# A graph layer and a mixture of experts on one core: one-hots stored chunk by chunk, and no 510-column zero products inside the adjacency's batches

## The chip, the cores and the metric

The kernel runs on 1 core of one Trainium2 chip. The metric is device time in microseconds (us) of the whole program, lower is better.

## The reference

A graph layer over 625 nodes and 10,000 weighted edges is followed by a mixture of 64 experts, two per node. Cut to what matters:

```python
def gnn(x, src, dst, w, W1, b1, g1, be1, W2, b2, g2, be2, eps):
    agg = segment_sum(w[:, None] * x[src], dst, num_segments=625)
    h = (agg + (1.0 + eps[0]) * x) @ W1 + b1          # 625x256 @ 256x256
    h = batchnorm(h, g1, be1) @ W2 + b2
    return batchnorm(h, g2, be2)

def ffn(x, Wr, br, W1, b1, W2, b2):                    # 64 experts, 256 -> 512 -> 256
    top, idx = top_k(x @ Wr + br, 2)
    gates = softmax(top)
    for e in range(64):
        y = relu(x @ W1[e] + b1[e]) @ W2[e] + b2[e]
        out += combine[:, e:e + 1] * y                 # combine: gates scattered by idx
    return out

x = x + gnn(layernorm(x), ...)
x = x + ffn(layernorm(x), ...)
```

## The kernel before

The program is written by hand for five engines with semaphores between them; nothing schedules it, so the order on each engine is the order in the text.

**The adjacency.** The weighted edge sum is a product with a 625x625 matrix, which TensorE builds in PSUM (`banks`). The edges, sorted by destination, lie in 80 chunks of 125 (`EROWS`, `EP`). First, the edges' numbers are loaded as 80 rows (`edge_rows`), VectorE works out a source part and a place for each (L670 to L676), and TensorE transposes them (L987), which puts an edge on each partition. VectorE then casts the numbers to 16 bits and splits the weights into three bf16 parts (L689 to L693, `EF` and `eW` in the tile `gnn_parameters`). Ten batches of 8 chunks follow (`BATCHES`, `BATCH`). For a batch, `onehots` on VectorE makes `Q` (60 columns a chunk, L699), `LO_e` (128 columns a chunk, L702) and the three weighted parts `Qw` (L706); in all of them the 8 chunks are the innermost index, so that the columns of one chunk lie 16 bytes apart. `LO_e` and `Qw` have two buffers; `onehots(it)` waits until batch it-2 is added. On TensorE, `add_batch` first loads the 8 destinations of the chunks from `offs` into registers of its sequencer (L1021), waits for the one-hots, and issues 24 products, 8 chunks by 3 parts, each with a weight load of 128 columns and 60 moving columns (L1026), that add into PSUM at the place in the register. After each batch stand one or two products of zeros with 510 columns (L1045), which add zero; in batches 3 to 8 also a transpose of the normed x (`xn_T`, L1033) and a product with W1 (`xw_product`, L1039). These two wait for copies by ScalarE, and since a wait holds TensorE's sequencer, everything behind it in the text, the next batch's register loads too, is held with it.

**The start.** GpSimd makes the identity and number tables (L433 and L435 write `iota_q` and `iota_n`, one value repeated 8 times). TensorE runs two products to warm up (L983), the transposes (L987, L992), then clears the banks (L1000) and adds (1 + eps) on the diagonal (L1007). ScalarE casts the sources (L521) for VectorE's L674.

**The rest.** When the adjacency stands (`s_adj`, L1075), it is copied out, multiplied (L1085), normed, multiplied with W2 (L1096), normed again and layer-normed, and the router chooses two experts per node. VectorE turns each choice's slot number into two one-hots, `HI` and `LO` (L863, L866, again with the 10 choices innermost, from the table `iota_m` that GpSimd makes at L466), ten products make the token table (L1169) that the row gathers use (L479), and ten more the gate table (`HIg`, L879, L1174). Then 17 units of four experts run (L1189 to L1218), each with 4 MB of weights. The ring holds five units: SyncE's queue loads eight pairs ahead (L352, L355), the others where their memory comes free, and unit c from 5 on only when unit c-5's products have run.

## Time and profile before

| | us |
|---|---|
| median of 3 runs (lowest to highest) | 267.73 (267.31 to 267.91) |
| the profiled execution's own time | 267.63 |
| its span in the profile | 265.9 |
| TensorE busy | 231.4 (87%) |
| VectorE busy | 97.3 (37%) |
| ScalarE busy | 44.4 (17%) |
| GpSimd busy | 33.9 (13%) |
| HBM read | 75.08 MB |

The page names TensorE's products PE, its weight loads PEld, VectorE DVE, ScalarE ACT, GpSimd POOL and SyncE SP; a q behind the name is the engine's sequencer, which reads instructions, waits and works on registers. L12 is line 12 of the kernel before. TensorE being busy 87% of the span does not tell what it is busy with or what would happen with less of it: a product's row holds its whole passage, while the next one starts before it is through. So the sections below look at starts, from one to the next, and at the sequencer's own rows. TensorE's clock has two levels, 1.2 and 2.4 GHz; 1.00 in a row means that the full one was granted all the time.

### The profile page before, as it was taken

To read this page: it belongs to the slowest core of one execution; us is meant where nothing else is said; L and a number is where in the kernel's file an instruction comes from. 1 tells how busy PE (TensorE), PEld (TensorE's weight loads), DVE (VectorE), ACT (ScalarE), POOL (GpSimd) and SP (SyncE) were. 2 spreads that over 40 slices of the span, in tenths; PEclk is the share of its full clock that TensorE was granted. 3 is DMA by queue.
4 is the path that set the end of the run, shared out by engine and by line. 5 is a ranking of instruction groups with operands and counts; after the bars stand their busy time and mean duration, and the time that the engine had idled before them with its cause. 6 is when DMAs were issued, how large, how long until landed. Compare 5 with 4: busy or idle time off the path is not lost.

```text
span 265.9 us, 4470 instructions
## 1 busy us (share of the span) xinstructions
PE 231.4 (87%) x1694; PEld 156.1 (59%) x1695; DVE 97.3 (37%) x267; ACT 44.4 (17%) x97; POOL 33.9 (13%) x61
## 2 busy tenths in 40 slices
PE   5879999996987999678999999999997788689691
PEld 1658698883666989645556665555545345345250
DVE  1965525304347827612233333332224112112112
ACT  2023000103033240001222112211222022021010
POOL 8100000006010000273221111111110000000000
PEclk9985568865899897999999999999999799799797
DMA  5999999700035024359999999999999999999503
GB/s 134 302 409 407 410 409 407 288 2 0 0 109 206 4 99 160 102 147 321 367 383 410 410 407 411 409 418 409 410 410 409 409 407 410 416 411 408 207 1 99
DMA packets 21595, 76.70 MB, mean 288 GB/s; under 512 B 2340, under 2 KB 3054, under 8 KB 21573
## 3 DMA queue, kind: packets, MB, share of 16 engines
q1 hardware_dynamic: 20304, 73.26, 70.5%
q0 software_dynamic: 816, 2.23, 3.0%
q10 hardware_dynamic: 452, 0.90, 1.1%
q8 instruction: 16, 0.26, 0.4%
q14 instruction: 7, 0.05, 0.0%
HBM read 75.08 MB, written 1.30 MB: 287 GB/s over the span
## 4 chain that ended last, share of the span: by engine, by line
PE 56%; DMA 15%; SPq 13%; DVE 8%; issue 3%; ACT 3%; ACTq 0%; DVEq 0%; POOLq 0%
DMA w_ring<-in_L_ffn_W 13%; PE banks L1026 11%; PE banks L1218 8%; PE banks L1189 8%; PE banks L1208 6%; SPq L355 5%; PE banks L1085 5%; SPq L352 5%; PE banks L1039 3%; PE banks L1196 2%; PE banks L1201 2%; PE banks L1045 2%; PE banks L978 1%; SPq L384 1%; DMA xn_or_hT<-xf_rows,idx 1%
## 5 line engine op out<-in xcount | busy, mean ns | idle before, releaser
L1218 PE MATMUL banks<-adjacency,windows 128*125 128x256 f32 x170 | 46.1, 405 | 0.7 <-ACT adjacency L592 0.7
L1218 PEld LDWEIGHTS banks<-adjacency,windows 128*125 128x125 f32 x170 | 30.9, 198 | 20.2 <-issue 16.9
L897 DVE COPY edge_rows<-banks 128x512 f32<-128x512 f32 x17 | 11.8, 691 | 81.8 <-PE banks L1189 81.8
L1189 PE MATMUL banks<-w_ring,onehot_sources 128*32 128x512 f32 x224 | 28.5, 627 | 8.8 <-DMA w_ring<-in_L_ffn_W 8.3
L1026 PE MATMUL banks<-onehot_sources 125*128 125x60 bf16 x240 | 29.4, 296 | 3.2 <-issue 3.2
L1026 PEld LDWEIGHTS banks<-onehot_sources 125*128 125x128 bf16 x240 | 27.4, 147 | 7.4 <-issue 7.3
L479 POOL DMA_INDIRECT xn_or_hT<-xf_rows,idx x17 | 18.2, 1071 | 88.7 <-PE banks L1182 52.5
L1208 PE MATMUL banks<-w_ring,edge_rows 128*32 128x256 f32 x448 | 27.1, 382 | 0.7 <-ACT edge_rows L588 0.7
L588 ACT ACTIVATE edge_rows<-nT_xw 128x512 f32<-128x512 f32 x17 | 10.7, 632 | 80.7 <-DVE nT_xw L891 80.7
L1208 PEld LDWEIGHTS banks<-w_ring,edge_rows 128*32 128x32 f32 x448 | 13.3, 109 | 12.4 <-issue 5.0
L1189 PEld LDWEIGHTS banks<-w_ring,onehot_sources 128*32 128x32 f32 x224 | 6.9, 111 | 21.0 <-DMA w_ring<-in_L_ffn_W 10.7
L891 DVE TENSOR_TENSOR nT_xw<-banks,b1T 128x512 f32<-128x512 f32 x16 | 11.1, 691 | 15.9 <-PE banks L1196 15.9
L978 PE MATMUL banks<-ident 128*128 128x128 f32 x114 | 16.6, 307 | 0.0
L978 PEld LDWEIGHTS banks<-ident 128*128 128x128 f32 x114 | 15.9, 222 | 0.1
L1085 PE MATMUL banks<-adjacency,nT_xw 125*128 125x360 f32 (+1 forms) x40 | 13.7, 512 | 2.0 <-ACT adjacency L548 2.0
L1085 PEld LDWEIGHTS banks<-adjacency,nT_xw 125*128 125x128 f32 x40 | 9.0, 229 | 6.3 <-issue 2.5
L1196 PEld LDWEIGHTS banks<-ident,edge_rows 128*128 128x128 f32 x68 | 9.8, 209 | 5.0 <-DVE edge_rows L897 4.4
L1196 PE MATMUL banks<-ident,edge_rows 128*128 128x128 f32 x68 | 11.8, 297 | 0.9 <-DVE edge_rows L897 0.9
L592 ACT ACTIVATE adjacency<-banks 128x256 f32<-128x256 f32 x17 | 6.5, 383 | 36.2 <-PE banks L1208 36.2
L699 DVE TENSOR_TENSOR windows<-windows,gnn_parameters 125x480 bf16<-125x480 f16 x10 | 4.1, 406 | 20.1 <-PE banks L1026 20.1
L1201 PE MATMUL banks<-fb2s,adjacency 64*128 64x256 f32 x32 | 11.1, 428 | 0.0
L466 POOL IOTA windows<- 128x1280 f16 x1 | 4.2, 4175 | 53.3 <-PE banks L1075 53.3
(201 smaller groups left out, 248.7 us busy)
## 6 DMA issues: line engine op xcount, KB each, us to landing
w_ring<-in_L_ffn_W SPq DMA_DIRECT2D x52, 1024.0 KB, 17.9
w_ring<-in_L_ffn_W SPq DMA_DIRECT2D x8, 512.0 KB, 12.6
adjacency<-in_L_ffn_W SPq DMA_DIRECT2D x3, 1024.0 KB, 16.0
onehot_sources<-in_L_ffn_W SPq DMA_DIRECT2D x3, 1024.0 KB, 19.1
gnn_parameters<-in_L_ffn_W SPq DMA_DIRECT2D x3, 1024.0 KB, 15.6
nT_xw<-in_L_ffn_W SPq DMA_DIRECT2D x3, 1024.0 KB, 18.2
xf_rows<-xn_or_hT SPq DMA_DIRECT2D x1, 640.0 KB
xs<-in_x ACTq DMA_DIRECT2D x1, 560.0 KB
```

The costliest lines, as they stand in the source:

```text
L352: sp.dma_start(w1r(pair % (2 * RING)), f1[:, pair * 2:pair * 2 + 2, :]).then_inc(s_w1[pair // 2 % RING], 16)
L355: sp.dma_start(w2r(pair % (2 * RING)), f2[:, pair * 2:pair * 2 + 2, :]).then_inc(s_w2[pair // 2 % RING], 16)
L479: pool.indirect_dma_start(out=xg[:, s, :], out_offset=None, in_=xf_dram, in_offset=bass.IndirectOffsetOnAxis(ap=column, axis=0), bounds_ch ...
L897: dve.tensor_copy(hn[:, par, :], ps[1][:, 0:HID]).then_inc(s_hnc, 1)
L978: mm(ps[bank][:, 384:512], idt[:, :], idt[:, :], start=True, stop=True)
L1026: ins = mm(banks[:, bass.ds(place, COLS)], LO_e[:, buf, :, j], Qw[:, buf, k, :, j], start=False, stop=False, skip_group_check=True)
L1085: ins = mm(h_bank(0, o, c)[:, 0:b - a], xw[:, s, o * 128:(o + 1) * 128], AT[0:NP, s, a:b], start=(s == 0), stop=(s == NT - 1))
L1189: ins = mm(ps[1][rows, 0:HID], xgT[:, par, k, rows], w1e(slot, h)[:, k * HID:(k + 1) * HID], start=(k == 0), stop=(k == 1))
L1196: ins = pe.transpose(ps[2][:, j * 128:(j + 1) * 128], hn[:, par, j:HID:4], idt[:, :])
L1201: mm(ps[3][:, par * D:(par + 1) * D], chosen, fb2s[:, :], start=True, stop=False, skip_group_check=True)
L1208: ins = mm(ps[3][rows, par * D:(par + 1) * D], hr[:, par, j, rows], w2e(slot, h)[:, j * D:(j + 1) * D], start=False, stop=(j == 3), skip_g ...
L1218: ins = mm(total(t), pick[:, par, t, :], ys[:, par, :], start=(isinstance(c, int) and c == 0 and t % 2 == 0), stop=False, skip_group_check ...
```

## The change

All one-hots are stored with the chunk (or the choice) outside and its columns side by side: `LO_e[:, buf, j, :]`, `Qw[:, buf, k, j*COLS:(j+1)*COLS]`, `LO[:, m, :]`, `HI`, `HIt` and `HIg` likewise. The values that they are compared or multiplied with (`EF`, `eW`, `lhf`, `tok`, `gate_p`) are stored twice side by side, and VectorE's operands are written as runs of two columns. The number tables become one, `iota_c`; `iota_m` and its semaphore go. `Qw` and `HIg` are made by three instructions each instead of one, `LO` by two halves with a signal each, and the token table's products wait for their half. In the adjacency's batches the 13 zero products go. At the start, the six clears stand ahead of everything on TensorE, the two warm-up products go, VectorE casts the sources itself, and ScalarE loads its function table with a first small square root.

```diff
-        (LO_e, Qw), (w1_9, xgT) = region("onehot_sources", 2560, [
-            [([EP, 2, 128, BATCH], BF16), ([EP, 2, PARTS, COLS, BATCH], BF16)],
+        (LO_e, Qw), (w1_9, xgT) = region("onehot_sources", 2560, [
+            [([EP, 2, BATCH, 128], BF16), ([EP, 2, PARTS, BATCH * COLS], BF16)],
...
-            pool.iota(iota_q[:, :, :], pattern=[[1, COLS], [0, BATCH]], base=0, channel_multiplier=0,
-                      allow_small_or_imprecise_dtypes=True)
-            pool.iota(iota_n[:, :, :], pattern=[[1, 128], [0, BATCH]], base=0, channel_multiplier=0,
+            pool.iota(iota_c[:, :], pattern=[[1, 128]], base=0, channel_multiplier=0,
                       allow_small_or_imprecise_dtypes=True).then_inc(s_cst, 1)
...
-            pool.wait_ge(s_adj, 1)
-            pool.iota(iota_m[:, :, :], pattern=[[1, 128], [0, TOPK * NT]], base=0, channel_multiplier=0,
-                      allow_small_or_imprecise_dtypes=True).then_inc(s_im, 1)
...
+            act.wait_ge(s_zero, 1)
+            act.activation(warm[:, :], zero[0:1, 0:1], ACT.Sqrt)
             act.wait_ge(s_ed, 48)
...
-            act.activation(e_f[:, 0, :], e_src[:, :], ACT.Copy).then_inc(s_sf, 1)
...
             link(dve.tensor_reduce(lowest, e_dst[:, :], AX.X, ALU.min))
+            dve.tensor_copy(srcf, e_src[:, :])
...
-            dve.wait_ge(s_sf, 1)
...
-            link(dve.tensor_copy(eW[:, 0, :], w))
-            dve.tensor_copy(EF[:, :, :], ps[7][0:EP, 0:2 * EROWS].rearrange("p (f c) -> p f c", f=2))
-            link(dve.tensor_tensor(eR[:, :], w, eW[:, 0, :], ALU.subtract))
-            link(dve.tensor_copy(eW[:, 1, :], eR[:, :]))
-            link(dve.tensor_tensor(eW[:, 2, :], eR[:, :], eW[:, 1, :], ALU.subtract))
+            link(dve.tensor_copy(eW[:, 0, :, :], w.unsqueeze(2).to_broadcast(twice)))
+            for f in range(2):
+                dve.tensor_copy(EF[:, f, :, :], ps[7][0:EP, f * EROWS:(f + 1) * EROWS].unsqueeze(2).to_broadcast(twice))
+            link(dve.tensor_tensor(eC[:, :], w, part(0), ALU.subtract))
+            link(dve.tensor_copy(eW[:, 1, :, :], eC[:, :].unsqueeze(2).to_broadcast(twice)))
+            link(dve.tensor_tensor(eW[:, 2, :, :], eC[:, :].unsqueeze(2).to_broadcast(twice), eW[:, 1, :, :], ALU.subtract))
+            def numbers(count):
+                return iota_c[0:EP, 0:count].rearrange("p (c two) -> p c two", two=2).unsqueeze(1).to_broadcast(
+                    [EP, BATCH, count // 2, 2])
+            def spread(pairs, count):
+                return pairs.unsqueeze(2).to_broadcast([EP, BATCH, count // 2, 2])
+            def cells(t):
+                return t.rearrange("p (b c two) -> p b c two", b=BATCH, two=2)
...
-                dve.tensor_tensor(Q[:, buf, :, :], iota_q[0:EP, :, :], EF[:, 1, cols].unsqueeze(1).to_broadcast(shape),
+                dve.tensor_tensor(cells(Q[:, buf, :]), numbers(COLS), spread(EF[:, 1, cols, :], COLS),
                                   ALU.is_equal).then_inc(s_dh, 1)
...
-                dve.tensor_tensor(Qw[:, buf, :, :, :], Q[:, buf, :, :].unsqueeze(1).to_broadcast(shape),
-                                  eW[:, :, cols].unsqueeze(2).to_broadcast(shape), ALU.mult).then_inc(s_oh, 1)
+                for k in range(PARTS):
+                    ins = dve.tensor_tensor(cells(Qw[:, buf, k, :]), cells(Q[:, buf, :]),
+                                            spread(eW[:, k, cols, :], COLS), ALU.mult)
+                ins.then_inc(s_oh, 1)
...
-            dve.tensor_tensor(LO[:, :, :], iota_m[0:NP, :, :], lhf[:, 0, :].unsqueeze(1).to_broadcast([NP, 128, TOPK * NT]),
-                              ALU.is_equal).then_inc(s_lh, 1)
+            for half in range(2):
+                some = slice(half * NT, (half + 1) * NT)
+                dve.tensor_tensor(paired(LO[:, some, :]), slot_numbers(128, NT), choice_values(lhf[:, 0, some, :], 128, NT),
+                                  ALU.is_equal).then_inc(s_lh, 1)
...
+            pe.wait_ge(s_zero, 1)
+            for b in range(LAST - 1):
+                clear(b)
             pe.wait_ge(s_cst, 1)
-            for _ in range(WARM[0]):
-                mm(ps[0], idt[:, :], idt[:, :].unsqueeze(1).to_broadcast([128, 4, 128]), start=True, stop=True)
...
-                        ins = mm(banks[:, bass.ds(place, COLS)], LO_e[:, buf, :, j], Qw[:, buf, k, :, j],
+                        ins = mm(banks[:, bass.ds(place, COLS)], LO_e[:, buf, j, :], Qw[:, buf, k, j * COLS:(j + 1) * COLS],
                                  start=False, stop=False, skip_group_check=True)
...
-                for _ in range(2 if b < 3 else 1):
-                    mm(ps[0][:, 0:(STEP + WIN) * NT], zero[:, 0:128], zero[:, 0:(STEP + WIN) * NT], start=False, stop=False,
-                       skip_group_check=True)
...
-            pe.wait_ge(s_lh, 1)
             for m in range(TOPK * NT):
-                ins = mm(ps[2][:, 0:ALL_UNITS], LO[:, :, m], HIt[:, :, m], start=(m == 0), stop=(m == TOPK * NT - 1))
+                if m % NT == 0:
+                    pe.wait_ge(s_lh, m // NT + 1)
+                ins = mm(ps[2][:, 0:ALL_UNITS], LO[:, m, :], HIt[:, m, :], start=(m == 0), stop=(m == TOPK * NT - 1))
```

TensorE, from the start to the first batch, before. Lines of `ident` alone are the warm-up, of `windows_and_nodes` alone the clears, of both the diagonals:

```order
L983 MATMUL banks<-ident 128x512 [waits constants_made]
L983 MATMUL banks<-ident 128x512
L987 MATMUL banks<-ident,edge_rows 125x80 [waits edge_fields_ready,edges_loaded]
L987 MATMUL banks<-ident,edge_rows 125x80 x2
L992 MATMUL banks<-ident,dlo 1x80 [waits offsets_ready]
L992 MATMUL banks<-ident,dlo 1x80
L1000 MATMUL banks<-windows_and_nodes 128x510 [waits zeros_made]
L1000 MATMUL banks<-windows_and_nodes 128x510 x5
L1007 MATMUL banks<-ident,windows_and_nodes 128x18x5 [waits constants_made]
L1007 MATMUL banks<-ident,windows_and_nodes 128x18x5 x5
L1000 MATMUL banks<-windows_and_nodes 128x510 [waits offsets_copied]
L1007 MATMUL banks<-ident,windows_and_nodes 128x17x5
```

The clears stood between the transposes and the diagonals, with two warm-up products ahead of all. The same stretch of TensorE after the change:

```order
L1004 MATMUL banks<-windows_and_nodes 128x510 [waits zeros_made]
L1004 MATMUL banks<-windows_and_nodes 128x510 x5
L1021 MATMUL banks<-ident,edge_rows 125x80 [waits edge_fields_ready,edges_loaded,constants_made]
L1021 MATMUL banks<-ident,edge_rows 125x80 x2
L1026 MATMUL banks<-ident,dlo 1x80 [waits offsets_ready]
L1026 MATMUL banks<-ident,dlo 1x80
L1011 MATMUL banks<-ident,windows_and_nodes 128x18x5 [waits constants_made]
L1011 MATMUL banks<-ident,windows_and_nodes 128x18x5 x5
L1004 MATMUL banks<-windows_and_nodes 128x510 [waits offsets_copied]
L1011 MATMUL banks<-ident,windows_and_nodes 128x17x5
```

The six clears now run before the edges are there, and the diagonals come right behind the transposes. TensorE between two batches, with the end of one and the start of the next, before (TENSOR_LOAD and the 16 ISA rows bring 8 destinations into registers, L1026 ISA puts one into a product's address):

```order
L1026 MATMUL banks<-onehot_sources 128x60 x3
L1045 MATMUL banks<-windows_and_nodes 128x510
L1039 MATMUL banks<-gnn_parameters,nT_xw 125x256 [waits normed_transpose_copied]
L1039 MATMUL banks<-gnn_parameters,nT_xw 125x256
L1033 MATMUL banks<-ident,xn_or_hT 128x125 [waits normed_ready,xw_copied]
L1033 MATMUL banks<-ident,xn_or_hT 128x125
L1021 TENSOR_LOAD offs
L1021 ISA x16
L1026 ISA [waits onehots_ready]
```

A zero product stood ahead of the product with W1; the register work is the last thing before the next batch. The same place after:

```order
L1045 MATMUL banks<-onehot_sources 128x60 x3
L1058 MATMUL banks<-gnn_parameters,nT_xw 125x256 [waits normed_transpose_copied]
L1058 MATMUL banks<-gnn_parameters,nT_xw 125x256
L1052 MATMUL banks<-ident,xn_or_hT 128x125 [waits normed_ready,xw_copied]
L1052 MATMUL banks<-ident,xn_or_hT 128x125
L1040 TENSOR_LOAD offs
L1040 ISA x16
L1045 ISA [waits onehots_ready]
```

Only the zero product is gone; the 17 register rows stay where they were.

## Rows read from the trace of the kernel before

**Rows 1.** Busy by stretch; columns: engines with instructions, TensorE clock, DMA share, GB/s

```profile
15.80:32.00 16.20, 15.20 (x105) 11.93 (x105) 7.86 (x24) 4.38 (x8) 0.00 (x0) 0.55 1.03 409
32.00:56.60 24.60, 23.76 (x154) 21.12 (x155) 8.08 (x13) 2.80 (x9) 0.00 (x0) 0.78 0.80 319
62.60:69.50 6.90, 6.90 (x14) 4.25 (x15) 1.37 (x5) 0.00 (x0) 2.25 (x1) 0.57 0.00 0
69.50:76.30 6.80, 6.80 (x28) 5.09 (x27) 2.46 (x11) 1.41 (x3) 0.00 (x0) 1.00 0.00 0
118.20:248.00 129.80, 117.70 (x1030) 68.19 (x1030) 37.72 (x67) 22.27 (x48) 16.87 (x25) 0.97 1.02 398
```

**Rows 2.** Chain of waits, first and last batches; columns: start us, us, what

```profile
14.39 1.42 issue
15.81 2.94 PE banks L1026 x24
18.75 0.85 PE banks L1045 x2
19.82 2.94 PE banks L1026 x24
...
32.05 2.95 PE banks L1026 x24
...
35.42 1.71 PE banks L1039 x4
37.13 0.42 PE banks L1033 x2
...
56.77 2.73 PE banks L1026 x24
...
60.64 1.85 ACT adjacency L548 x4
```

**Rows 3.** TensorE's sequencer at L1021, 16.6 to 19.75; durations ns, starts us

```profile
L1021 PEldq FUSED_REGOPS  x8: 146/146/151, 17.4 to 19.4; - x8
...
L1021 PEldq TENSOR_LOAD <-offs x1: 615/615/615, 16.8 to 16.8; - x1
```

**Rows 4.** The sequencer at L1026, 15.6 to 16.62 us

```profile
L1026 PEldq FUSED_REGOPS  x8: 37/37/47, 15.7 to 16.5; - x8
```

**Rows 5.** Timeline of the start; columns: start us, us, engine, what, idle before

```profile
6.77 0.28 DVE L674 TENSOR_TENSOR edge_rows<-edge_rows 80x125 f32<-80x125 f32 x1 [2.04 <-ACT edge_rows L521]
...
7.27 0.28 DVE L676 SCALAR_TENSOR_TENSOR edge_rows<-edge_rows 80x125 f32<-80x125 f32 x1
...
8.62 0.24 DVE L689 CAST gnn_parameters<-banks 125x80 bf16<-125x80 f32 x1 [0.23 <-PE banks L987]
...
9.91 0.41 DVE L699 TENSOR_TENSOR windows<-windows,gnn_parameters 125x480 bf16<-125x480 f16 x1
...
10.24 0.68 DVE L702 TENSOR_TENSOR onehot_sources<-windows,gnn_parameters 125x1024 bf16<-125x1024 f16 x1
...
10.84 0.90 DVE L706 TENSOR_TENSOR onehot_sources<-windows,gnn_parameters 125x1440 bf16<-125x1440 bf16 x1
...
11.22 2.71 PE L1007 MATMUL banks<-ident,windows_and_nodes 125*128 125x90 f32 x12
...
12.21 0.24 DVE L718 TENSOR_SCALAR flags<-w,span 1x53 int32<-1x53 f32 x1
```

**Rows 6.** Timeline of the router's end, 100 to 117 us

```profile
100.36 0.83 DVE L827 TENSOR_TENSOR edge_rows<-iota_c,ixf 125x640 f32<-125x640 f16 x1
...
108.81 0.82 DVE L866 TENSOR_TENSOR edge_rows<-windows,lhf 125x1280 f16<-125x1280 f16 x1
...
109.68 0.79 PE L1169 MATMUL banks<-edge_rows 125*128 125x26 f16 x10 [1.92 <-DVE edge_rows L866]
...
112.00 1.66 PE L1174 MATMUL banks<-windows,edge_rows 125*128 125x78 bf16 x10 [0.33 <-DVE windows L879]
...
115.21 0.48 PE L1182 MATMUL banks<-ident,xn_or_hT 128*128 128x128 f32 x2 [0.44 <-DMA xn_or_hT<-xf_rows,idx]
```

95 lines of the change are left out of this document (48 added, 47 removed).

## The prediction

> **What bounds the kernel now.** I read the views in this order: busy time by stretch, the chain of waits, the rows of TensorE's own sequencer, and last the timeline where an edit touches it.
>
> Busy time by stretch, from the end. From 118.2 us, where the first unit's products free the ring and the refills begin, until 248 us the DMA engines are busy all the time, at 398 GB/s in the mean [rows 1]. TensorE looks nearly as busy there, but the weights still to come are a fixed amount at a fixed rate. So the second half neither shrinks nor grows, and it begins when the first unit runs: whatever the first 118 us lose, the end loses too, one to one. The change touches none of these loads. What it gives must come from three places on the way to the first unit: the start, the ten batches, and the token table.
>
> In the batches the busy view misleads. 16.2 us from 15.8 on hold 15.2 us of TensorE work [rows 1], and the chain of waits counts a batch as 2.94 us of L1026 and 0.85 us of two zero products [rows 2]. Who believes that takes out the 13 zero products, halves the strided ones, and finds 18 us. But between the end of the zero products (18.75 + 0.85 = 19.60) and the next batch (19.82) are 0.2 us without work, and the first batch comes after 1.42 us of "issue" [rows 2]. That asks for the sequencer's rows. There, batch 0 is eight address updates from 15.7 to 16.5 with the 24 products issued between them [rows 4], one TENSOR_LOAD at 16.8 of 0.615 us, and eight rounds of register work that begin from 17.4 to 19.4, 0.29 us apart, so are through at 19.7 [rows 3]; batch 1's first product starts at 19.82 [rows 2]. That fills the whole 4.01 us from batch 0 to batch 1, while the array has work for 3.8. **The sequencer, not the array, sets the period of the first batches**, and the zero products lie in the array's spare time.
>
> From batch 4 on, the array adds the product with W1 and a transpose: 2.95 + 0.43 + 1.71 + 0.42 = 5.51 us at 1.2 GHz [rows 2], above the sequencer (one zero product is half of the 0.85). The full clock is granted for about half of that stretch (0.78 in the mean) [rows 1], and the five periods from 32.05 to 56.77 take 24.7 us, 4.94 each [rows 2].
>
> **The change, part by part.** The sum is made against the profiled execution's own 267.63 us, which is 0.10 under the median of the runs shown.
>
> *Start.* Today VectorE idles for 2.04 us up to 6.77, for ScalarE's cast [rows 5]. Its own cast goes into that gap: with about 0.15 us more for it, L674 starts at 4.9, and the edge fields are ready at 5.7 rather than 7.55, 1.85 earlier. TensorE is free then: six clears of 0.43 [rows 2] are 2.6 us from about 1.3 on. Behind the transposes the casts cost more, by one instruction and by 160 instead of 80 elements in four of them. From L689 to L699 is 8.62 to 9.91, 1.29 us now [rows 5]; I add 0.4, somewhat over one row of 0.24. In the one-hots, L699 to L702 is 0.33 us for 480 elements, so three instructions of 480 in place of L706's 0.90 take 0.33 + 0.33 + 0.41 = 1.07, 0.17 more [rows 5]. Sum: 1.85 - 0.4 - 0.17 = **1.3 us earlier** at L718, whose end at 12.45 releases the register loads. The diagonals (2.71 us [rows 5]) start about 7.2 and end at 9.9, under L718's new end of 11.2; if they ended later they would still lie beside the first register loads, some 3 us of them.
>
> *Zero products in batches 0 to 3.* They vanish from an array that waits anyway. What the sequencer saves is their issue: it lies between 16.5 and 16.8 together with the last three products' [rows 3, 4], and I give it 0.07 us in each of three batches. **0.2 us**; ends 0 and 0.8 (the 0.2 us gaps and more closing).
>
> *The strided products.* In L1026's 2.94 us the last product takes some 0.3, which leaves (2.94 - 0.3) / 23 = 115 ns from one to the next. The row is 2.94 at 15.81 and 2.73 at 56.77 [rows 2], the same at half clock but for a neighbour's overlap. Spacing goes with the moving columns: 78 strided ones in L1174 need (1.66 - 0.33) / 9 = 148 ns, 26 in L1169, with the same strided weights, (0.79 - 0.22) / 9 = 63 ns [rows 6], at full clock both. So the moving operand is the slow one, and the weights cost no more than 63 ns at 2.4 GHz. I take 60 ns at 2.4 GHz. At 1.2 GHz the bounds are 60 (all regained) and 115 (nothing); if weights bind there, twice the 63 of the full clock lies at the upper end, so I take 110. A batch's 24 products are then 2.64 us at half clock and 1.44 at full. In batches 0 to 3 all of this is hidden below the sequencer's 3.95: it is worth nothing there.
>
> The Trainium skill, "TensorE: Matmul & The Clock Gate", section "LDWEIGHTS (loading the stationary operand)", gives a weight load as its columns over 1.2 GHz, 107 ns for 128 whatever the clock. The 63 ns of L1169 contradict it at full clock. By the page, a batch would be 24 x 107 = 2.57 us at both clocks, and the sum would be smaller by some 0.1 us, at the last batch.
>
> From batch 4 on, at half clock: 2.64 + 1.71 + 0.42 = 4.77 us in the array; in the sequencer 3.95 plus the issue of six fp32 products and their waits, which I put at 0.65, 4.6. At full clock the array needs under 3, and 4.6 stands. Half and half gives 4.7, against 4.94; the fifth, without a transpose, 0.1 less. 5 x 0.24 + 0.1 = **1.3 us**. Ends: 1.7 (4.6 throughout) and -0.3 (nothing from the layout, half clock throughout: 2.95 + 1.71 + 0.42 = 5.08 in four periods, 4.66 in the fifth). TensorE's sequencer waits there for ScalarE's copies of the last transpose, with the next batch's register loads behind it. It asks only after the 24 products' issue, 0.9 us [rows 4], which covers the two copies; I cost them at nothing. Without that cover each would come in, in four batches.
>
> *Last batch.* From its start to the copies is 56.77 to 60.64 [rows 2]. One zero product (0.43) goes, and 24 x 5 ns: **0.5 us**; ends 0.4 and 1.6 (full clock).
>
> *Token table.* LO's 1280 elements take 0.82 us, so each half 0.49, the second 0.41 behind the first: 0.08 more. Five of the ten products now run beside the second half, 5 x 0.06 = 0.3 less [rows 6]. **0.2 us**; the low end is below, with VectorE's rate.
>
> *Hidden, at no price.* GpSimd's table of slot numbers was wanted only at L863, over 40 us behind it. The gate table's three instructions cost 0.15 us more; the gather that releases L1182 at 115.21 hides it, 1.5 us behind L1174's end at 113.66 [rows 6]; if that cover were gone, 0.15. ScalarE's table load moves ahead of its first work.
>
> *VectorE's rate.* The sum needs VectorE to keep its rate with operands in runs of two. Rows give both ends: 1440 against 480 elements are 0.49 us apart, 0.51 ns an element [rows 5]; L827, whose second operand is a 4-byte one repeated, needs 0.83 us for 640, 1.04 ns an element over the same 0.16 [rows 6]. No row has runs of two; all its operands are 2-byte ones side by side as L699's are, so I take the fast one. The slow one is a rival below.
>
> The Trainium skill, "Advanced Engine Details and Errata", section "2x-1p Requirements", asks for 16-bit data, 4-byte alignment and unit step in the most-minor dimension. Pairs meet that, which is the case of the sum; no row here shows it for runs of two.
>
> Sum: 1.3 + 0.2 + 1.3 + 0.5 + 0.2 = 3.5 us, so 267.63 - 3.5 = **264.1 us**.
>
> **The rivals.**
>
> *The array was the bound after all.* Then 13 zero products of 0.43 (5.5 us) and 240 x 55 ns (13.2 us) go: 267.6 - 18.7, **249 us**. For it speaks the chain's share; against it the register rows, which fill the period.
>
> *VectorE falls to the slow rate.* 480 elements are then 0.58 us from start to start and 1024 1.15; one-hots of batch 0 take 0.58 + 1.15 + 0.58 + 0.58 + 0.66 = 3.55 us instead of 2.0, +1.5 at the start. At the token table +0.75, and the 0.2 are gone. In the batches 3.55 still fits under the sequencer's 4, with two buffers. 3.5 - 2.5 = 1.0 gained: **266.6 us**.
>
> *The clock turns kind.* L1085 starts at 62.6 and gets half the clock for most of 6.9 us: 14 products there, 28 in the next 6.8 [rows 1]. If the full clock comes 3 us sooner, 1.5 us more are gained: **262.6 us**; as much again if another stretch at half clock falls away.
>
> *The clock turns against it: slower than before.* With the zero products gone the array idles for a third or more of each early batch and comes to L1085 with less work behind it. Its price: the 6.8 us from 69.5 on at 1.00 [rows 1] would take twice that, 264.1 + 6.8 = **270.9 us**; it decides the sign once more than 3.5 us of work at full clock runs at half. Against it: L1085 is uninterrupted work and begins at half clock already. The Trainium skill, "TensorE: Matmul & The Clock Gate", section "HAM oscillation — how this bites in real kernels", says that gaps in TensorE's work bring the lower clock back; it is the rule that speaks against this change. The trace agrees in part: even with the zero products the first batches ran at 0.55.
>
> **How the numbers follow.** Main forecast, 263.3 to 265.3: 0.55. Kind clock, 260.8 to 263.3: 0.14. Slow VectorE, or nothing from the layout at half clock, 265.3 to 267.0: 0.17. Array-bound, near 249: 0.03. Clock against it, 266.5 to 271: 0.07. No effect at all: 0.04. The likeliest gives 264.1. The range reaches into the cases beside it until under 0.2 is left out: 261.6 to 266.4. Faster by over 0.2% (0.5 us, about what a measurement of this kernel can tell from no change) is all below 267.2: 0.89. Within it: 0.05, slower: 0.06.
>
> **What would show it.** Batches 0 to 3 start 3.9 to 4.0 us apart, with over 1 us in each in which the array is idle while the register work is as dense as now. The products are 60 ns apart at full clock and about 110 at half. The first batch starts at 14.5. Periods are 4.6 to 4.8 from batch 4 on. 480 elements still take about 0.41 us. The refills begin at about 114.7, and all behind them keeps its length. I am wrong if batches come closer than 3.8 us apart (the sequencer wasn't the bound), if 480 elements take over 0.6 us (VectorE's rate), or if L1085's 40 products take much other than 13.7 us (the clock).

## The result, and the profile after

The changed kernel takes 258.53 us in the median (258.25 to 260.18, four runs), the kernel before 267.82 (267.31 to 268.69) beside it: a ratio of 0.966, 95% interval 0.961 to 0.971. That is 9.3 us where 3.5 were forecast, and below the range. Here and below a time is the median over all executions of a kernel, while a ratio (with its 95% interval in brackets) leaves out those that took over 1.5% longer than its fastest. The profiled execution is 258.25 us with a span of 256.4, against 267.63 and 265.9; the 9.4 us between these two are what has to be accounted for.

First the chain of waits of the changed kernel, columns as in [rows 2]. L1045 is the strided product that was L1026, L1058 the product with W1 (L1039), L1052 the transpose (L1033), L1101 the adjacency product (L1085).

```profile
14.64 1.41 PE banks L1045 x24
...
18.55 1.41 PE banks L1045 x24
...
30.61 1.39 PE banks L1045 x24
32.01 1.86 PE banks L1058 x4
33.87 0.42 PE banks L1052 x2
34.29 0.36 issue
34.65 1.41 PE banks L1045 x24
...
50.13 0.74 issue
50.88 1.10 PE banks L1045 x24
...
53.31 1.85 ACT adjacency L540 x4
```

A batch's 24 products take 1.41 us, not 2.94 [rows 2]. Batch 0 starts 1.17 us earlier than 15.81. Batches 0 to 3 keep nearly their old distance (14.64, 18.55, then 22.61, 26.58, 30.61), and from batch 4 on the distance stays the same, 4.02 to 4.09 us, where it was 4.90 in the mean (five periods in the 24.51 us from batch 4's first product at 32.05 to batch 9's at 56.56). Between batches the array now waits ("issue").

Busy time by stretch, changed kernel, columns as in [rows 1]: batches 0 to 3, batches 4 to 8, the first and the second part of L1101, the refills.

```profile
14.60:30.60 16.00, 6.08 (x98) 5.25 (x98) 9.38 (x32) 3.25 (x7) 0.00 (x0) 1.00 1.03 409
30.60:50.90 20.30, 15.66 (x149) 12.17 (x150) 7.87 (x20) 3.00 (x9) 0.00 (x0) 0.83 1.02 408
55.20:61.90 6.70, 6.65 (x15) 4.18 (x16) 1.45 (x5) 0.00 (x0) 0.00 (x0) 0.60 0.00 0
61.90:68.60 6.70, 6.70 (x28) 5.02 (x27) 2.46 (x11) 1.41 (x3) 0.00 (x0) 1.00 0.00 0
112.00:240.00 128.00, 119.11 (x1030) 68.93 (x1030) 37.59 (x67) 22.29 (x48) 15.09 (x24) 0.96 1.01 397
```

In the first stretch 15.20 us of TensorE work [rows 1] have become 6.08, and the stretch is 0.2 us shorter: there the array did not set the time. (The clock of 1.00 there is not a reading, since the trace has no clock record before 36.65 us; the distance of the products tells more, (1.41 - 0.25) / 23 = 50 ns, which is 60 columns at 1.2 GHz.) The adjacency product meets the same clock as before, and its 40 products take 13.40 us where they took 13.73. The refills run at 397 GB/s as before at 398.

TensorE's sequencer in the changed kernel, 15.4 to 18.5 us, which answers to [rows 3]:

```profile
L1040 PEldq FUSED_REGOPS  x8: 146/146/151, 16.2 to 18.1; - x8
L1040 PEldq SEQ_ASSERT  x8: 18/18/18, 16.4 to 18.4; - x8
L1040 PEldq TENSOR_LOAD <-offs x1: 627/627/627, 15.5 to 15.5; - x1
```

TENSOR_LOAD, then eight rounds 0.28 us apart, each with an assertion, through at 18.4; batch 1 starts at 18.55. The register work is the same as before and as dense. Batch 4 shows what changed. The sequencer in the kernel before, last address update and TENSOR_LOAD, and ScalarE's copy for which the product with W1 waits:

```profile
L1026 PEldq FUSED_REGOPS  x8: 37/37/42, 32.0 to 32.8; - x8
...
L1021 PEldq TENSOR_LOAD <-offs x1: 587/587/587, 33.6 to 33.6; - x1
...
31.78 0.38 ACT L539 ACTIVATE nT_xw<-banks 128x250 f32<-128x250 f32 x1 [7.59 <-PE banks L1033]
```

And in the changed kernel:

```profile
L1045 PEldq FUSED_REGOPS  x8: 37/37/42, 30.5 to 31.3; - x8
...
L1040 PEldq TENSOR_LOAD <-offs x1: 594/594/594, 31.5 to 31.5; - x1
```

Before, 0.8 us pass between the two; after, 0.14 (31.34 to 31.48). In both the program has the last address's products, the product with W1 and a transpose in between, before also one zero product. The wait of batch 4 is not for ScalarE: its copy is through at 32.16, before the last address update. In batches 4 to 8 of the kernel before 0.5 to 1.2 us pass between the two, in those of the changed kernel 0.11 to 0.24. While the array is behind, the issue behind it is held back; when the array keeps up, that wait is gone. By what means the sequencer is held, no row shows.

The start and the router's end in the timeline of the changed kernel (columns as in [rows 5]):

```profile
6.91 0.33 DVE L686 CAST gnn_parameters<-banks 125x160 bf16<-125x160 f32 x1 [0.16 <-PE banks L1021]
...
8.64 0.41 DVE L708 TENSOR_TENSOR windows<-iota_c,gnn_parameters 125x480 bf16<-125x480 f16 x1
8.97 0.68 DVE L710 TENSOR_TENSOR onehot_sources<-iota_c,gnn_parameters 125x1024 bf16<-125x1024 f16 x1
...
11.08 0.24 DVE L727 TENSOR_SCALAR flags<-w,span 1x53 int32<-1x53 f32 x1
...
100.98 0.89 DVE L885 TENSOR_TENSOR edge_rows<-iota_c,lhf 125x640 f16<-125x640 f16 x2
101.53 0.69 PE L1186 MATMUL banks<-edge_rows 125*128 125x26 f16 x10 [1.60 <-DVE edge_rows L885]
...
107.31 0.48 PE L1199 MATMUL banks<-ident,xn_or_hT 128*128 128x128 f32 x2 [1.69 <-DMA xn_or_hT<-xf_rows,idx]
```

VectorE keeps its rate with operands in runs of two: 480 elements in 0.41 us and 1024 in 0.68, the durations of [rows 5]. From L686 to L708 are 1.73 us in place of 1.29, L727 begins at 11.08 instead of 12.21, and the token table's two halves take 0.89 us in place of 0.82 while L1186 takes 0.69 instead of 0.79 [rows 6].

Cut at the starts of stages, the difference of the spans (9.5 us) is:

| piece | before | after | gained | forecast |
|---|---|---|---|---|
| start of batch 0 | 15.81 | 14.64 | 1.17 | 1.3 |
| batches 0 to 3 | 16.24 | 15.97 | 0.27 | 0.2 |
| batches 4 to 8 | 24.51 | 20.26 | 4.25 | 1.3 |
| last batch to adjacency product | 6.02 | 4.37 | 1.65 | 0.5 |
| adjacency product to first unit's transpose (115.21, 107.31) | 52.63 | 52.06 | 0.57 | 0.2 |
| from there to the last unit's first product (248.42, 240.34) | 133.2 | 133.0 | 0.2 | 0 |
| from there to the end of the span | 17.5 | 16.1 | 1.4 | 0 |

### The profile page after: what moved, and what is told of

It is laid out like the page before. It is cut to its first block, busy times and chain, and to the rows that moved or that the text cites. A ratio compares the mean times of both kernels' runs of the same rounds, so it can differ in the third digit from the quotient of the medians.

```text
span 256.4 us, 4455 instructions
## 1 busy us (share of the span) xinstructions
PE 207.8 (81%) x1677; PEld 135.2 (53%) x1678; DVE 99.7 (39%) x292; ACT 43.0 (17%) x96; POOL 27.2 (11%) x58
## 4 chain that ended last, share of the span: by engine, by line
PE 51%; DVE 16%; SPq 15%; DMA 8%; issue 6%; ACT 2%; DVEq 0%; POOLq 0%; ACTq 0%
PE banks L1235 10%; PE banks L1225 9%; PE banks L1206 8%; SPq L354 7%; SPq L351 6%; DMA w_ring<-in_L_ffn_W 6%; PE banks L1101 5%; PE banks L1045 5%; DVE onehot_sources L714 3%; PE banks L1213 2%; PE banks L1218 2%; PE banks L1058 2%; DVE onehot_sources L710 2%; DMA xn_or_hT<-xf_rows,idx 1%; PE banks L999 1%
## 5 line engine op out<-in xcount | busy, mean ns | idle before, releaser
L1235 PEld LDWEIGHTS banks<-adjacency,windows 128*125 128x125 f32 x170 | 30.4, 195 | 19.1 <-issue 15.9
L1206 PE MATMUL banks<-w_ring,onehot_sources 128*32 128x512 f32 x224 | 29.8, 653 | 7.1 <-DMA w_ring<-in_L_ffn_W 6.6
L1225 PE MATMUL banks<-w_ring,edge_rows 128*32 128x256 f32 x448 | 28.8, 400 | 0.7 <-ACT edge_rows L580 0.7
L470 POOL DMA_INDIRECT xn_or_hT<-xf_rows,idx x17 | 18.2, 1068 | 90.2 <-PE banks L1199 55.1
L1045 PE MATMUL banks<-onehot_sources 125*128 125x60 bf16 x240 | 13.2, 225 | 16.8 <-DVE onehot_sources L714 12.9
L1045 PEld LDWEIGHTS banks<-onehot_sources 125*128 125x128 bf16 x240 | 11.8, 119 | 19.8 <-issue 19.8
L1225 PEld LDWEIGHTS banks<-w_ring,edge_rows 128*32 128x32 f32 x448 | 13.9, 113 | 13.1 <-issue 6.1
L999 PE MATMUL banks<-ident 128*128 128x128 f32 x114 | 15.7, 296 | 0.0
L1101 PE MATMUL banks<-adjacency,nT_xw 125*128 125x360 f32 (+1 forms) x40 | 13.4, 502 | 2.0 <-ACT adjacency L540 2.0
L999 PEld LDWEIGHTS banks<-ident 128*128 128x128 f32 x114 | 14.9, 210 | 0.2
L462 POOL COPY adjacency<-ident 64x128 f32<-64x128 f32 x16 | 4.4, 282 | 79.9 <-PE banks L1101 62.2
L1101 PEld LDWEIGHTS banks<-adjacency,nT_xw 125*128 125x128 f32 x40 | 8.9, 225 | 6.2 <-issue 2.1
L714 DVE TENSOR_TENSOR onehot_sources<-windows,gnn_parameters 125x480 bf16<-125x480 bf16 x30 | 10.4, 401 | 0.0
## 6 DMA issues: line engine op xcount, KB each, us to landing
w_ring<-in_L_ffn_W SPq DMA_DIRECT2D x52, 1024.0 KB, 18.5
```

Of the source, the lines that this page charges most:

```text
L470: pool.indirect_dma_start(out=xg[:, s, :], out_offset=None, in_=xf_dram, in_offset=bass.IndirectOffsetOnAxis(ap=column, axis=0), bounds_ch ...
L714: ins = dve.tensor_tensor(cells(Qw[:, buf, k, :]), cells(Q[:, buf, :]), spread(eW[:, k, cols, :], COLS), ALU.mult)
L999: mm(ps[bank][:, 384:512], idt[:, :], idt[:, :], start=True, stop=True)
L1045: ins = mm(banks[:, bass.ds(place, COLS)], LO_e[:, buf, j, :], Qw[:, buf, k, j * COLS:(j + 1) * COLS], start=False, stop=False, skip_group ...
L1101: ins = mm(h_bank(0, o, c)[:, 0:b - a], xw[:, s, o * 128:(o + 1) * 128], AT[0:NP, s, a:b], start=(s == 0), stop=(s == NT - 1))
L1206: ins = mm(ps[1][rows, 0:HID], xgT[:, par, k, rows], w1e(slot, h)[:, k * HID:(k + 1) * HID], start=(k == 0), stop=(k == 1))
```

## The experiments

The theory: at the batches' start the sequencer sets the period, and the contiguous moving operand is what took the array out of the way from batch 4 on; the zero products matter only while the array is behind. The main rival: the array bound everything, the zero products among it. A second question is the 1.6 us behind the first unit.

### The zero products, one way and the other

The kernel before, without its 13 zero products:

```
-                for _ in range(2 if b < 3 else 1):
-                    mm(ps[0][:, 0:(STEP + WIN) * NT], zero[:, 0:128], ...)
```

> The kernel before, with the 13 zero products taken out and nothing else; they add zero. Theory (the gain came from the moving columns side by side, and the array alone was the bound from batch 4 on): products stay 115 ns apart, batches 0 to 3 stay 3.9 to 4.0 us apart, batches 4 to 8 come down by about 0.4 us each and the last by 0.4: 2.5 us gained, 265.2 us. Rival (the zero products, with what they keep from the sequencer and the clock, were the gain): 6 us or more gained, 261 us or less.

Measured: 267.26 us, ratio 0.9945 (0.990 to 0.999). Timeline of TensorE:

```profile
31.46 2.94 PE L1026 MATMUL banks<-onehot_sources 125*128 125x60 bf16 x24 [0.66 <-issue]
```

The products are as far apart as ever, batches 0 to 3 keep their 4 us with a microsecond of idle array in each, and the adjacency product starts at 60.16, 2.4 us earlier, as expected. The total missed its expectation by 2 us, because the first unit begins only 0.85 us earlier. Busy by stretch says where: the first 10.2 us of the router's stage in this kernel (it starts at 89.05),

```profile
89.00:99.20 10.20, 10.12 (x49) 8.74 (x50) 2.43 (x18) 3.67 (x8) 0.00 (x0) 0.62 0.15 64
```

and the first 10.2 us of the same stage in the kernel before (it starts at 92.52):

```profile
92.50:102.70 10.20, 10.15 (x62) 9.20 (x63) 4.46 (x24) 4.13 (x10) 0.00 (x0) 0.83 0.34 134
```

49 products against 62, at a clock of 0.62 against 0.83. How long this stage runs at half clock differs from run to run, also between kernels that are the same up to its end: the longest stretch at half clock is 3.4 us in the changed kernel's two profiles, 10.2 or 13.7 in those of others. From the end of the adjacency product to the first unit's transpose are 38.7 to 39.1 us with 3.4, and 41.2 to 41.5 with 10.2. That is worth some 2.5 us and explains most of the spread of totals below, so I compare starts of stages there.

The zero products put back into the changed kernel:

```
+                for _ in range(2 if b < 3 else 1):
+                    mm(ps[0][:, 0:(STEP + WIN) * NT], zero[:, 0:128], ...)
```

> The kernel after, with the 13 zero products put back where they were. Theory: hidden in batches 0 to 3; from batch 4 on the array has 1.4 + 0.4 + 1.9 + 0.4 = 4.1 us of work at half clock against the sequencer's 4.05, so near nothing, and 0.4 at the last batch: 0.5 to 1 us slower than the kernel after, 259.3 us. Rival (the zero products were the gain): 5 us or more slower, 263 us or more.

Measured: 258.39 us, 0.964 (0.959 to 0.968): no difference from the changed kernel, where 0.5 to 1 us more were expected. Batches start as in it, from 14.70 to 50.94, and the adjacency product at 55.20. With contiguous operands the zero products cost nothing up to there, and nothing that the total shows.

### The layout alone

I first wrote and read one operand 16 bytes apart in the changed kernel. The moving one:

```
-                    ins = dve.tensor_tensor(cells(Qw[:, buf, k, :]), ...
+                    ins = dve.tensor_tensor(Qw[:, buf, k, :].rearrange("p (c two b) -> p b c two", ...), ...
-   Qw[:, buf, k, j * COLS:(j + 1) * COLS]
+   Qw[:, buf, k, j:COLS * BATCH:BATCH]
```

> The kernel after, with only Qw, the moving operand of the batches' products, stored 16 bytes apart again (VectorE writes it so, TensorE reads it so); LO_e stays side by side. Theory (the moving columns' stride was the cost): 115 ns from product to product, 2.9 us a batch, batches 4 to 8 above 4.6 us: 4 to 6 us slower than the kernel after, 263.5 us. Rival (the weight load's stride was the cost): 52 ns, 258.5 us.

And the weights (`LO_e`), in the same way:

> The kernel after, with only LO_e, the weights of the batches' products, stored 16 bytes apart again; Qw stays side by side. Theory (moving columns): 50 to 60 ns from product to product, periods 4.05 us, 258.5 us within 0.5. Rival (weights): 115 ns from product to product, 4 us or more slower.

Measured: 296.69 us (ratio 1.104, 1.097 to 1.111) and 279.07 (1.039, 1.032 to 1.045). Both totals say nothing on TensorE, since VectorE became the bound. Its rows, first the kernel with the strided moving operand, then that with the strided weights:

```profile
L714 DVE TENSOR_TENSOR onehot_sources<-windows,gnn_parameters x30: 2257/2522/2547, 9.7 to 82.7; 125x480 bf16<-125x480 bf16 x30
```

```profile
L710 DVE TENSOR_TENSOR onehot_sources<-iota_c,gnn_parameters x10: 4680/4754/4784, 9.1 to 65.3; 125x1024 bf16<-125x1024 f16 x10
```

480 elements written 16 bytes apart take 2.5 us instead of 0.4, 1024 take 4.75 instead of 0.68. The spacing of the products is still to be read there: 108 ns with the moving operand strided, 61 to 62 with the weights.

To have the reads alone, two more kernels keep the writes contiguous and let only TensorE read 16 bytes apart, so the one-hots are read in a wrong order and the adjacency has other values:

```
-   Qw[:, buf, k, j * COLS:(j + 1) * COLS]
+   Qw[:, buf, k, j:COLS * BATCH:BATCH]
```

> The kernel after, with only TensorE's reading of the moving operand changed: Qw is written side by side as after, and its 60 columns are read 16 bytes apart as before. The columns read are then those of other chunks, so the adjacency's values are wrong; the work and its sizes are the same. Theory (stride of the moving operand is what the layout took away): about 108 ns from product to product as in e3, batches 0 to 3 still 4.0 us apart, 4.5 to 4.9 from batch 4, the register load held back behind the products' issue as before, L1101 starts 3 to 5 us later than after. Rival (weights): 52 ns and no change.

> The kernel after, with only TensorE's reading of the weights changed: LO_e is written side by side and its 128 columns are read 16 bytes apart; the adjacency's values are wrong, the work the same. Theory: 62 ns from product to product as in e4, periods 4.05 us, L1101 starts within 0.5 us of after. Rival: 100 ns or more, and 3 us or more later.

Timeline of TensorE with the moving operand strided:

```profile
30.70 2.77 PE L1045 MATMUL banks<-onehot_sources 125*128 125x60 bf16 x24 [0.84 <-issue]
35.49 2.80 PE L1045 MATMUL banks<-onehot_sources 125*128 125x60 bf16 x24
```

With the weights strided:

```profile
30.68 1.69 PE L1045 MATMUL banks<-onehot_sources 125*128 125x60 bf16 x24 [1.90 <-DVE onehot_sources L714]
```

Moving operand strided: some 108 ns, the first four periods still 4.0 us, then 4.2 to 4.8 with TENSOR_LOAD held back again (36.0 to 36.8), and the adjacency product 3.1 us later than in the changed kernel; 3 to 5 were expected. Its total (297.82) can't be compared, since other values send tokens to other experts and more work is run behind. Weights strided: 61 to 62 ns, batches as in the changed kernel, adjacency product 0.08 us later, 259.86 us (0.971, 0.964 to 0.977; its values are others too, so I rest nothing on the total). So the moving operand is the slow one. It does not carry the whole gain from batch 4 on, though. From batch 4's first product to the adjacency product are 30.5 us in the kernel before, 28.7 without its zero products, 27.6 with only the moving operand read strided, and 24.6 in the changed kernel. Of the 5.9 us, then, about 1.8 are the zero products (which cost nothing once the operands are contiguous), about 1.1 the weights' stride on top of a strided moving operand (115 ns against 108), and 3.0 the moving operand. The full clock does not come in the same batches of these four, so the parts are rough.

### The start

Only the order of the start is undone: ScalarE casts the sources, the warm-up products come before the clears.

```
+            act.activation(e_f[:, 0, :], e_src[:, :], ACT.Copy).then_inc(s_sf, 1)
-            dve.tensor_copy(srcf, e_src[:, :])
+            dve.wait_ge(s_sf, 1)
...
+            for _ in range(WARM[0]):
+                mm(ps[0], idt[:, :], ...)
```

> The kernel after, with the start as before: clears behind the transposes, two warm-up products, ScalarE's cast of the sources and no early table load. Theory: the first batch starts 1.2 us later and the end comes 1.2 us later, 259.7 us. Rival (the start's gain is swallowed, since the end hangs on the loads): 258.5 us.

Measured: 261.85 us (0.980, 0.975 to 0.985), batch 0 at 16.38, so 1.74 later, and the adjacency product 1.64 later: what the start gives reaches the array one to one. The rest of the miss in the total is the router's half clock again (10.2 us from 88.94 on).

### What the sequencer costs

Register loads of the addresses twice over:

```
+                nc.values_load_multi_w_load_instructions(offs[0:1, cols], engines=[PE], ...)
```

> The kernel after, with each batch's 8 destinations brought into registers twice (one TENSOR_LOAD and 16 register instructions more a batch, 2.9 us of the sequencer). Theory (the sequencer sets the period of all batches now): every period grows from 4.05 to 6.9 us, ten times 2.85, 28 us slower, about 287 us. Rival (the register work runs beside the array's and isn't the bound): under 10 us slower.

One run gave 292.48 us, where 287 were expected. From its chain of waits:

```profile
21.07 3.41 issue
24.48 1.41 PE banks L1047 x24
...
27.89 3.63 issue
```

The period is 6.8 to 7.2 us, 2.9 more than 4.05, and the adjacency product starts 31 us later at 86.26. Eight values cost 2.9 us of sequencer time a batch (TENSOR_LOAD's 0.6 and eight rounds of 0.28), and all of it is on the path.

Then the loads without their range check (two of a value's instructions go; what is computed is the same):

```
-   max_val=(LAST - 1) * 512 + STEP * NT)
+   max_val=(LAST - 1) * 512 + STEP * NT,
+   skip_runtime_bounds_check_because="every destination is at most NODES - 1")
```

> The kernel after, with the destinations loaded without the runtime check of their bounds, which takes the 16 register instructions of each batch away and leaves the TENSOR_LOAD (the kernel makes the destinations from node numbers, so they are in bounds). Theory (sequencer is the bound): the sequencer's part falls from 4.0 to 1.8 us, and VectorE's 2.0 us of one-hots or the array's 1.4 to 3.7 us set the period; 2.4 us at the start and about 1.5 us in each of nine periods, 12 to 16 us less up to L1101. The loads of the first eight pairs end at 53 us whatever comes, so some of it may be lost there: 244 to 248 us. Rival (the array is the bound): under 3 us gained.

Measured: 241.06 us, ratio 0.9025 (0.895 to 0.910), which **beats both kernels** and the 244 to 248 expected. TensorE's timeline:

```profile
14.03 1.39 PE L1046 MATMUL banks<-onehot_sources 125*128 125x60 bf16 x24 [0.22 <-issue]
17.38 1.40 PE L1046 MATMUL banks<-onehot_sources 125*128 125x60 bf16 x24 [1.96 <-DVE onehot_sources L714]
20.23 1.41 PE L1046 MATMUL banks<-onehot_sources 125*128 125x60 bf16 x24 [1.45 <-DVE onehot_sources L714]
22.11 1.39 PE L1046 MATMUL banks<-onehot_sources 125*128 125x60 bf16 x24
...
29.00 0.83 PE L1046 MATMUL banks<-onehot_sources 125*128 125x60 bf16 x24
```

Batch 0 starts 2.2 us earlier, batches are 1.6 to 3.4 us apart, at first bound by VectorE's one-hots, and the adjacency product starts at 37.0, 18.2 us earlier. From batch 5 on the array is behind again, at the full clock, and here 24 contiguous products take 0.83 us, 28 ns from one to the next (0.64 in all). In the changed kernel they take 1.10 at the full clock: there they come only as fast as the sequencer issues them, its eight address updates in 0.84 us (38.64 to 39.48 in batch 6).

The same edit on the kernel before:

> The kernel before, with the destinations loaded without the runtime check of their bounds (16 register instructions fewer a batch), layout and zero products as before. Theory (in the kernel before the array is close behind the sequencer): batches 0 to 3 come down from 4.05 to 3.8 us, the array's work, later ones hardly; 2.2 us at the start and 1 us in the batches, more only if the fuller array gets the full clock: 3 to 6 us gained, 264 to 261 us. Rival (the sequencer alone was the bound before too, and the layout did nothing): 15 us or more gained, 252 us or less.

Measured: 261.73 us (0.978, 0.972 to 0.985). Its chain of waits:

```profile
16.79 2.75 PE banks L1027 x24
19.55 0.85 PE banks L1046 x2
20.40 2.71 PE banks L1027 x24
```

No "issue" is left, the array sets the period now (3.2 to 3.6 us at first, where 3.8 were expected), and the zero products stand on the path. The check's removal is worth about 6 us on the kernel before and 17.5 on the changed one (258.53 to 241.06); the change is worth 9 us with the check and about 20.7 without (261.73 to 241.06). Neither limit can be seen in full while the other stands. My rival, 252 or less for this kernel, falls.

### The 1.6 us behind the first unit

The first guess was the clock: the changed kernel's first unit runs at half clock (its 16 products take 3.63 us, 1.96 before), yet it ends sooner. If that half clock cost what it seems to, more warm-up products ahead of it would gain again. With 28 in place of 5:

```
-WARM = (2, 6, 17, 8, 15, 5, 5)
+WARM = (2, 6, 17, 8, 15, 5, 28)
```

> The kernel after, with 28 products of the identity instead of 5 ahead of the first unit's gathered rows (they write a bank that is read by nobody), so that TensorE isn't idle for 1.7 us there. In the kernel after the first unit's products run at half clock, 3.6 us instead of 1.9 twice. Theory: the first unit gets the full clock, the refills start 1.6 us earlier and the units behind them 3 us earlier, and since the loads set the end, 1.5 to 2 us are gained: 256.8 us. Rival (the end hangs on something else): no change, 258.5 us.

Measured: 261.62 us (0.972, 0.964 to 0.980), where 256.8 were expected. Timeline:

```profile
107.16 6.49 PE L999 MATMUL banks<-ident 128*128 128x128 f32 x56
113.49 0.40 PE L1199 MATMUL banks<-ident,xn_or_hT 128*128 128x128 f32 x2
```

The products take 0.23 us each, 6.49 in all, and hold the transpose up till 113.49. That is 6.2 us later than in the changed kernel: 3.4 of them are the products, which run on after the gathered rows have landed at 109.97, and 2.8 the router's stage, which ran at half clock for 13.7 us. I had mis-sized the products. From the transpose to the end are 147.5 us, less than in any other kernel here. With 12:

> The kernel after, with 12 products of the identity instead of 5 ahead of the first unit's rows. In e8 28 of them took 6.5 us (0.23 each) and ended 3.3 us after the rows had landed; 12 take 2.8 us and end as the rows land. Theory: the first unit at full clock and nothing delayed, so the stretch from the first unit's row transpose to the end, 149.1 us in the kernel after, is 147.5 as in e8, and the whole is 1.5 us shorter. Rival (the end hangs on the loads alone and those don't move with the first unit): that stretch stays at 149.

```profile
107.59 0.47 PE L1199 MATMUL banks<-ident,xn_or_hT 128*128 128x128 f32 x2
108.63 1.92 PE L1206 MATMUL banks<-w_ring,onehot_sources 128*32 128x512 f32 x16 [0.56 <-ACT onehot_sources L575]
```

Nothing is delayed and the first unit runs at full clock; still it measured 261.82 us (0.980, 0.973 to 0.987), with 151.5 us from the transpose to the end instead of 149.1. A first unit at full clock does not decide the rest: it came with one of the longest stretches here and, with 28 products, with the shortest.

A part of the length goes with how the refills land. In the trace of the changed kernel the first 1 MB loads come down mostly 2.6 us apart; in the kernel before and in this one they come in pairs, some 4.6 and then 1.0 us. I tested the spacing of the first issues as its cause, by holding the first refill until the first unit's second product was through too, on top of the 12 warm-up products:

```
+                if c == RING:
+                    sp.wait_ge(s_g2, 1)
```

> The kernel of e9, with the first refill (unit 5's first weights) held until the first unit's second products have run too, so that its four transfers are issued together, some 5 us later. Theory (the spacing of the first refills decides whether transfers land evenly or in pairs, and pairs cost 2 us at the end): even landings, 2.5 us apart, and a stretch from the first unit's row transpose to the end no longer than e9's 151.5 although the loads start 5 us later. Rival (only the start of the loads counts): 3 to 5 us longer.

Measured: 262.53 us (0.979, 0.970 to 0.987). The first refill was issued 6.8 us later relative to the transpose, the landings became even (2.5 to 3.6 us apart), and the stretch to the end is 153.1 us: of 6.8 us lost at the front, 1.6 are left at the end. That lies between both expectations. Even landings go with a shorter way, but I can't say from this what sets the pattern.

The changed kernel once more, to see whether its pattern was chance:

> The kernel after, unchanged, beside e13 and e14 on the same chip. Theory (as measured): 0.966 of the kernel before, the first unit at half clock, landings 2.6 us apart and 149 us from the first unit's row transpose to the end. Rival (what lies behind the first unit is chance from run to run): landings in pairs, and a stretch 2 us longer.

259.71 us (0.970, 0.960 to 0.979), first unit at half clock, landings 2.6 us apart, 148.7 us to the end: it comes again. Last, the 12 warm-up products on the kernel without the check:

> The kernel of e7 (no bounds check) with 12 products of the identity ahead of the first unit's rows, as in e9. Theory: with the first unit at full clock the refills begin 1.6 us earlier, but their transfers then land in pairs 5 us apart, as in the kernel before, e9 and e12, and the last unit's weights land 2 us later behind the same bytes; so nothing is gained over e7: 0.9025 of the kernel before, within 0.005. Rival (a first unit at full clock is worth its 1.6 us): 0.897 or less.

242.54 us (0.908, 0.900 to 0.915): nothing gained on the 0.9025 without them, and 148.6 us to the end with landings 3.4 and 2.1 apart, so the pairs did not come, against that part of the expectation.

Cut in three, the stretch behind the first unit's transpose shows more:

| us | transpose to first refill's issue | to the last unit's first product | to the end | first landings |
|---|---|---|---|---|
| before | 3.0 | 130.2 | 17.5 | pairs |
| changed | 4.7 | 128.4 | 16.1 | even |
| changed, again | 4.5 | 128.3 | 15.9 | even |
| 28 warm-up products | 2.9 | 128.6 | 16.0 | even |
| 12 warm-up products | 3.0 | 131.1 | 17.5 | pairs |
| 12, first refill held | 9.8 | 127.2 | 16.1 | even |

The half clock of the changed kernel's first unit costs 1.7 us at the refills' start, and the landings give 1.8 back. The gain lies in the third column. The last unit in the chain of waits and busy by stretch, before and changed:

```profile
248.42 2.68 PE banks L1189 x16
251.10 1.95 PE banks L1218 x4
...
248.40:253.05 4.65, 4.63 (x22) 1.98 (x23) 0.69 (x1) 0.00 (x0) 0.00 (x0) 0.63 0.30 122
```

```profile
240.34 1.92 PE banks L1206 x16
242.27 1.06 PE banks L1235 x4
...
240.30:243.35 3.05, 3.01 (x22) 1.36 (x23) 0.69 (x1) 0.00 (x0) 0.00 (x0) 1.00 0.83 333
```

The same 20 products take 4.63 us at a granted clock of 0.63 and 2.99 at 1.00, 1.6 us less, which is the 1.4 and a little that comes back behind them. In all traces but the one with other experts' work (297.82 us) the last part is either 15.9 to 16.2 us, with the last unit at full clock, or 17.5 to 17.7, with part of it at half. What decides between the two is not shown; the changed kernel had the full clock both times, and with the zero products put back it had not.

## Why the prediction was right and wrong

**Start (1.3, measured 1.17): right.** The casts behind the transposes cost 0.44 more (0.4 forecast). Putting the old order back costs 1.74, so the start is worth a little more than the difference of the two kernels shows.

**Zero products in batches 0 to 3 (0.2, measured 0.27): right**, and for the reason given: periods of 4.0 us with and without them, in either layout. The rival that the array was the bound all along (249 us) falls.

**Batches 4 to 8 (1.3, measured 4.25): this step failed, in both of its terms.** The prediction took 110 ns for a contiguous product at half clock, from "if weights bind there, twice the 63 of the full clock". They don't: the products are 50 ns apart at half clock, which is their 60 columns, and 24 take 1.41 us where 2.64 were put. Even the lower bound of 60 ns was too high. And the 63 ns came from L1169, whose weights are strided. Read strided in the changed kernel, weights give 61 to 62 ns at full clock (1.66 us for 24 at 38.80) as at half (1.69 at 46.91): that price neither doubles nor stands for contiguous weights. The array's batch is 1.41 + 1.86 + 0.42 = 3.69 us at half clock, below the sequencer's.

The prediction also put the sequencer's period at 4.6 there, 0.65 us above the early batches, for the issue of six fp32 products. That figure hid a wait: the issue is held back while the array is behind, 0.8 us before and 0.14 after. So the period is 4.02 to 4.09 here, as in the early batches (3.9 to 4.1). 5 x (4.90 - 4.05) = 4.25 us, all of the step. (The forecast's 4.94 took 56.77, where the chain of waits enters the last batch; its first product starts at 56.56.) Of the two terms the sequencer's weighed more: with the array's 3.69 put right and 4.6 left as it was, the sum would have given the forecast's upper end of 1.7. My low bound of 4.6 was taken from rows in which the array was the bound, and could not tell what the sequencer alone needs.

The Trainium skill, "TensorE: Matmul & The Clock Gate", section "LDWEIGHTS (loading the stationary operand)", would give 107 ns for each weight load at any clock. Here whole pairs of load and product are 50 ns apart at half clock and 28 at full, so as a price from one product to the next the measurement decides against it, and with 2.57 us a batch the sum would have stayed as wrong as mine.

**Last batch (0.5, measured 1.65): mis-sized by the same 110 ns.** The 24 products ran at full clock and take 1.10 us instead of 2.73, 1.63 less; the term's upper end (1.6, for the full clock) was the right one. At half clock they would take 1.41, so the full clock is not what made the term large. The zero product's 0.43 did not come on top: 0.74 us of "issue" now stand ahead of the last product before the copies.

**Token table (0.2): right in size.** The two halves cost 0.07, the ten products gain 0.10. The stretch from the adjacency product to the first unit gains 0.57, of which 0.33 is L1101 itself, so 0.24 is left for the token table and all else.

**"The rest behind one to one" (0, measured 1.6): wrong.** Up to the last unit it came out near (133.0 us for 133.2), but by luck: the first unit at half clock starts the refills 1.7 us later behind the transpose, and landings that are even instead of in pairs give 1.8 back. The other 1.4 us are the last unit, which ran at full clock instead of partly at half. The refill rate itself is the same, as forecast. Why the landings are even and why the last unit had the full clock stays open.

**The clock, kind or turned against it.** Neither decided. L1101 keeps its half clock and its length, although the array before it idles much more. The full clock came for the whole last unit (1.4 us gained) and was lost at the first (1.7, which the landings gave back). The clock's stretch in the router's stage moves a total by 2.5 us, which is more than several terms of the sum.

The direction held, the mechanism of the early batches held, and the size was off by more than a factor of two, because the sequencer's need was read while the array held it back, and because the contiguous product was priced at twice a strided row's 63 ns without a row that asked for it.

## What to carry to other kernels

Where one resource sets the period in a part of a loop and another elsewhere, read what each needs alone from a stretch in which it is the one that is late; a period read while it waits for the other is not its own. Count what a sequencer does between instructions: loading eight addresses with their range checks cost 2.9 us a batch here, invisible in the busy time, and dropping the checks gave another 17 us once the layout was right, yet only 6 before. Before a price at one clock is doubled for the other, look for a row at the other; and see that the row has the layout that is to be priced. Keep the operand that streams through TensorE contiguous, but don't let the engine that writes it pay with strided writes.

## What the runs showed of the hardware

- **Strided operands of TensorE:** pairs of a load of 128 bf16 weight columns and a product of 60 moving ones are 50 ns apart at half clock and 28 at full when both are contiguous. With the moving operand 16 bytes apart they need 108 ns, with both strided 115, with the weights alone 61 to 62, each the same at half and at full clock.
- **Strided writes of VectorE:** 480 bf16 elements 16 bytes apart take 2.5 us instead of 0.41, and 1024 take 4.75 instead of 0.68, while runs of two elements keep the full rate.
- **The sequencer:** a TENSOR_LOAD takes 0.59 to 0.64 us (0.79 once, the first of the kernel before) and each checked value 0.28 us; issue is held back when the array is behind, by 0.5 to 1.2 us in batches 4 to 8 of the kernel before. The issue of 24 products with their eight address updates takes some 0.9 us, while the array at full clock needs 0.64 from the first to the last one's start.
- **Refills:** equal 1 MB loads from one queue land at first either evenly, mostly 2.6 us apart, or in pairs 4.6 and 1.0 apart. From the first issue to the last unit's first product the even ones take 127.2 to 128.6 us and the pairs 130.2 to 131.1 in the kernels of the table; what chooses the pattern is open.
- **The granted clock** in the router's stage stays at half for 3.4, 10.2 or 13.7 us at a stretch in different runs, 10.2 worth some 2.5 us against 3.4. In the last unit it is full or partly half, worth some 1.5 us.
